# Layer 3 placed behind the last row group, and gathers marked so that a row number out of range is no error

### What does this kernel compute?

```python
e = jnp.stack([tbl_0[ids[:, 0]], tbl_1[ids[:, 1]], ..., tbl_25[ids[:, 25]]], axis=1)   # tables of 1000 to 125000 rows x 128
combined = jnp.concatenate([dense[:, None, :], e], axis=1)                             # 2048 x 27 x 128
interactions = jnp.einsum('bfd,bgd->bfg', combined, combined)
z = jnp.concatenate([dense, interactions[:, iu, ju]], axis=1)                          # upper triangle, 351 pairs
h = jnp.concatenate([z, dense], axis=1)
h = jnp.maximum(h @ W_top1 + b_top1, 0.0)    # 607 x 512
h = jnp.maximum(h @ W_top2 + b_top2, 0.0)    # 512 x 256
y = h @ W_top3                               # 256 x 1
```

### What does the change do?

Five edits. The gathers carry `oob_is_err=False`. Layer 3 of block n-1 is issued behind the transposes of group 4, no longer ahead of them. Of the second half, VectorE copies groups 1 and 2 in place of 1 and 3, and ScalarE copies 0, 3 and 4 in place of 0, 2 and 4, with the copy of y behind group 4. The rounding of z stands ahead of the fourth lookup copy, no longer behind it. The first load of one-hot ids is issued by the SyncE queue ahead of the first table loads, no longer by the ScalarE queue.

```diff
--- before.py
+++ after.py
@@ -35,7 +35,7 @@
 OH_BASE = 1 + N_ROWS
 
 
-ON_DVE = [(1, 1), (1, 3)]
+ON_DVE = [(1, 1), (1, 2)]
 X_DVE = len(ON_DVE)
 X_ACT = 2 * XB - X_DVE
 
@@ -305,6 +305,7 @@
                 sp.dma_start(y[:, bass.ds(n * BLOCK, BLOCK)], y_row).then_inc(y_out, 16)
 
             sp.dma_start(idx[:, 0:2, :], idx_rows[:, 0:2, :]).then_inc(idx_ready[0], 16)
+            load_ids(sp, 0, 0)
             load_item(0)
             load_item(1)
             load_ids(sp, 1, 0)
@@ -379,6 +380,7 @@
                         nc.gpsimd.indirect_dma_start(
                             out=rows[:, j, at, :], out_offset=None, in_=tables[ROW_FEATS[at] - 1],
                             in_offset=bass.IndirectOffsetOnAxis(ap=idx[:, i, at:at + 1], axis=0),
+                            oob_is_err=False,
                         ).then_inc(rows_ready[j][g], 16)
 
             pool.wait_ge(z_low_ready, BLOCKS)
@@ -543,12 +545,10 @@
                 transpose_rows(n, 1, 1)
                 with pe.If(n > 0):
                     layer2(n)
-                for g in range(2, 4):
+                for g in range(2, XB):
                     transpose_rows(n, 1, g)
                 with pe.If(n > 0):
                     layer3(n)
-                for g in range(4, XB):
-                    transpose_rows(n, 1, g)
                 interactions(n, 1)
 
             pe.wait_ge(consts_ready, 2 + len(row_id))
@@ -625,22 +625,19 @@
                 act.wait_ge(gram_done, n * 4)
                 dense_to_xt(n)
                 for g in range(OB):
-                    lookups_to_xt(n, g)
                     if g == 3:
                         round_z(n - 1)
-                    if g < XB:
-                        rows_to_xt(n, 0, g)
+                    lookups_to_xt(n, g)
+                    rows_to_xt(n, 0, g)
                 round_h1(n - 1, 0)
                 rows_to_xt(n, 1, 0)
                 round_h1(n - 1, 1)
                 round_dense(n)
                 relu_h2(n - 1)
-                rows_to_xt(n, 1, 2)
+                rows_to_xt(n, 1, 3)
+                rows_to_xt(n, 1, 4)
                 copy_y(n - 1)
-                if XB > 4:
-                    rows_to_xt(n, 1, 4)
-
-            load_ids(act, 0, 0)
+
             for i in range(len(TABLE_ITEMS)):
                 round_item(i)
                 if i == 3:
@@ -662,7 +659,7 @@
             rows_to_xt(0, 1, 0)
             for i in range(len(TABLE_ITEMS), len(ITEMS)):
                 round_item(i)
-            rows_to_xt(0, 1, 2)
+            rows_to_xt(0, 1, 3)
             rows_to_xt(0, 1, 4)
             act.wait_ge(small_ready, 32)
             with act.Fori(1, BLOCKS) as n:
@@ -770,7 +767,7 @@
                 if more:
                     dense_low(n)
                     make_onehots(n + 1, AHEAD // 2, AHEAD)
-                rows_to_xt(n, 1, 3)
+                rows_to_xt(n, 1, 2)
                 for h in range(2):
                     g_from_psum(n, 1, h, not more)
 
@@ -801,8 +798,8 @@
             remainder(len(TABLE_ITEMS) + 1)
             g_from_psum(0, 0, 1)
             rows_to_xt(0, 1, 1)
+            rows_to_xt(0, 1, 2)
             remainder(len(TABLE_ITEMS) + 2)
-            rows_to_xt(0, 1, 3)
             dense_low(0)
             nc.vector.memset(zt_flat, 1.0).then_inc(z_low_ready, 1)
             make_onehots(1, AHEAD // 2, AHEAD)
```

### What does the profiler show before the change?

The page is one execution under the profiler, slowest core; times in us unless marked ns, Lnnn a source line. Parts: engine busy times, 40 slices in busy tenths (PEclk is TensorE's granted clock), DMA queues, the critical chain, the costliest instruction groups (busy, mean ns, idle before and its releaser), DMA issues.

```text
span 371.7 us, 14692 instructions
## 1 busy us (share of the span) xinstructions
PE 321.9 (87%) x6156; PEld 293.9 (79%) x6156; DVE 245.5 (66%) x677; ACT 106.6 (29%) x228; POOL 268.7 (72%) x287
## 2 busy tenths in 40 slices
PE   0877756999899989999699988999799987999797
PEld 0866646998699978998399976998699974999686
DVE  4889867975589286957279383984579482992221
ACT  2444510242223422241222421242222421333201
POOL 5877777777777777777777777777777777777720
PEclk9989969999999999999899999999999998999999
DMA  7999724462255324351244423452244522431320
GB/s 178 272 235 283 232 53 136 106 184 60 65 165 146 107 70 145 96 177 51 64 158 105 152 71 107 122 179 65 65 152 106 160 64 57 162 79 50 100 68 12
DMA packets 32275, 45.16 MB, mean 121 GB/s; under 512 B 19157, under 2 KB 22945, under 8 KB 32262
## 3 DMA queue, kind: packets, MB, share of 16 engines
q1 hardware_dynamic: 22798, 26.85, 24.1%
q0 software_dynamic: 8960, 17.97, 18.5%
q10 hardware_dynamic: 504, 0.17, 0.3%
HBM read 37.88 MB, written 7.09 MB: 121 GB/s over the span
## 4 chain that ended last, share of the span: by engine, by line
PE 53%; POOL 21%; issue 11%; DMA 7%; DVE 5%; ACT 2%; SPq 0%; ACTq 0%
POOL rows L379 21%; PE bank_oh L438 14%; PE bank_oh L439 13%; PE bank_c L421 9%; PE bank_x L403 6%; DMA stage<-tbl_dram 5%; DVE onehot L711 3%; DMA rows<-tbl_dram,idx 3%; PE bank_m L446 2%; PE bank_m L447 2%; PE bank_m L450 2%; PE bank_m L496 2%; DVE tab_low L690 2%; PE bank_x L521 1%; PE bank_oh L512 1%
## 5 line engine op out<-in xcount | busy, mean ns | idle before, releaser
L379 POOL DMA_INDIRECT rows<-tbl_dram,idx x272 | 263.0, 967 | 85.3 <-issue 80.1
L711 DVE TENSOR_SCALAR onehot<-ids_b,row_id 125x256 fp32r<-125x256 int32 x576 | 180.5, 388 | 8.7 <-PE bank_oh L439 5.3
L438 PE MATMUL bank_oh<-onehot,tab_high 125*128 125x256 f32 x576 | 150.9, 299 | 18.9 <-DVE tab_low L690 9.8
L439 PE MATMUL bank_oh<-onehot,tab_low 125*128 125x256 f32 x576 | 143.9, 286 | 0.0
L438 PEld LDWEIGHTS bank_oh<-onehot,tab_high 125*128 125x128 f32 x576 | 112.2, 195 | 25.6 <-issue 13.6
L439 PEld LDWEIGHTS bank_oh<-onehot,tab_low 125*128 125x128 f32 x576 | 112.6, 195 | 0.0
L421 PE MATMUL bank_c<-XT 128*27 128x27 f32 x4096 | 54.3, 194 | 17.4 <-issue 6.5
L421 PEld LDWEIGHTS bank_c<-XT 128*27 128x27 f32 x4096 | 45.6, 104 | 27.2 <-issue 24.8
L574 ACT COPY XT<-bank_oh 128x256 f32<-128x256 f32 (+1 forms) x80 | 31.6, 482 | 98.6 <-PE bank_oh L439 98.4
L403 PE MATMUL bank_x<-ident,rows 128*128 128x128 f32 x272 | 45.4, 287 | 10.5 <-DMA rows<-tbl_dram,idx 10.5
L722 DVE COPY stage<-bank_c 128x432 f32<-128x432 f32 x32 | 19.1, 603 | 42.6 <-PE bank_c L421 39.5
(11 more groups left out here) (56 smaller groups left out, 242.1 us busy)
## 6 DMA issues: line engine op xcount, KB each, us to landing
prods_dram<-stage SPq DMA_DIRECT2D x7, 864.0 KB
rows<-tbl_dram,idx POOLq DMA_INDIRECT x272, 2.7
ids_b<-ids_onehot_dram SPq DMA_DIRECT2D x8, 512.0 KB
stage<-tbl_dram SPq DMA_DIRECT2D x9, 448.0 KB
ids_b<-ids_onehot_dram SPq DMA_DIRECT2D x8, 384.0 KB
ids_b<-ids_onehot_dram SPq DMA_DIRECT2D x15, 128.0 KB, 3.2
stage<-prods_dram SPq DMA_DIRECT2D x56, 31.5 KB
xd_raw<-dense_t_dram SPq DMA_DIRECT2D x8, 128.0 KB
```

What stands on the lines that cost most here:

```text
L379: nc.gpsimd.indirect_dma_start(out=rows[:, j, at, :], out_offset=None, in_=tables[ROW_FEATS[at] - 1], in_offset=bass.IndirectOffsetOnAxis( ...
L438: nc.tensor.matmul(out, tab_high[0:KROWS, at, :], moving, start=(k == 0), stop=False)
L439: last = nc.tensor.matmul(out, tab_low[0:KROWS, at, :], moving, start=False, stop=(k == KTS[t] - 1))
L711: nc.vector.tensor_scalar(onehot[0:KROWS, at % OH_RING, :], ids_b[0:KROWS, t, :], row_id[KTS[t]][0:KROWS, k:k + 1], None, ALU.is_equal).th ...
```

### How long did it take before?

| | |
|---|---|
| median of 3 runs | 373.64 us |
| the profiled execution: its time, its span | 373.6 us, 371.7 us |
| PE (TensorE matmul) busy | 321.9 us (87%) |
| POOL (GpSimd) busy | 268.7 us (72%) |
| DVE (VectorE) busy | 245.5 us (66%) |
| ACT (ScalarE) busy | 106.6 us (29%) |
| granted TensorE clock, mean | 0.977 of full |
| first gather starts, last gather ends | 4.33 us, 349.95 us |
| first load of one-hot ids, issued by ACT's queue | from 0.75 us, for 0.42 us |
| chain that ended last | PE 53%, POOL 21%, issue 11%, DMA 7%, DVE 5% |

### Did it help?

The kernel now needs 0.89% less time.

The changed kernel takes 371.0 us (median of 8 runs, 369.71 to 372.2) against 373.69 us for the kernel before on the same chip (median of 8, 372.67 to 376.55). The ratio is 0.9911, 95% interval 0.9883 to 0.9939: faster by 0.9%, or 2.7 us.

A forecast was written before the change was run, and what follows sets the result against it. The prediction took GpSimd's gathers to bound the kernel: 263.0 + 85.3 = 348.3 us behind the first row numbers. With -0.1 us for the reordering and a most likely neutral flag, it forecast 373.4 us, range 366.5 to 376.0.

The forecast's parts named there:

- the likeliest case: Whole kernel: time within 0.5% of before, chance 0.62, with row addresses formed the same way, 0.94 us and a 0.3 gap.
- cheaper gathers by the flag: GpSimd's gathers: each 0.1 us shorter, 3.4 us a block, TensorE capping the gain at about 2 us in five blocks.
- GpSimd sets the pace: Main loop: 272 gathers of 967 ns plus 85.3 us of idle, nearly all issue gaps, 348.3 us end to end.
- The flag costs and saves nothing: GpSimd's gathers: row addresses most likely formed the same way, at 0.94 us and a gap of 0.3.
- Both of its ways out: Flag on the gathers: 0.1 us shorter each gives some 364 us; 0.05 us more on 272 gathers gives 387 us.
- All lie on TensorE's side of that: Blocks: moved layer 3, swapped copies and z rounding fall within TensorE's 3 to 4 us slack, shortening only the end.
- The first table loads are issued some 0.4 us later: Start of the kernel: later table loads, which TensorE makes good before GpSimd's pace takes over.
- The end of the loop: Behind the last gather: transpose at about 351.65, layer 3 to about 352.95 with the copy hidden below; gain 0.1 us.

### Why was the prediction right or wrong?

The prediction was 373.4 us, most likely within 0.5% of before; measured were 371.0 us, 0.9% faster. The range of 366.5 to 376.0 us held it, the likeliest case did not come. That the range held is luck: the only gain of this size that the prediction priced was cheaper gathers by the flag, and the gain came by ways that it did not name.

**The main cause.** The kernel runs at the pace of GpSimd's 272 gathers. A gather that starts while VectorE runs an operation with two inputs in SBUF is held until that operation is nearly over. The change rounds z earlier on ScalarE, so VectorE no longer waits for it, and its subtraction for the low part of z falls otherwise between the gathers: what they lose behind 60 us fell from 2.2 us to 1.1 us. This swap alone, put into the kernel before, gave a ratio of 0.9919, as much as the whole change; with it taken out of the changed kernel, the ratio went from 0.9911 to 0.9959, so about half of the gain was gone. The profiles before and after would by themselves give the larger share to the first gather, which starts 1.6 us earlier; but the changed kernel without the moved load, whose first gather starts at 4.88 us, was still at 0.9933. Over all kernels that were profiled, the swap is worth 0.8 to 2.0 us by the lengths of the gathers; the run with it alone gained 3.0 us (1.8 to 4.3), and what it gained beyond the gathers is not explained. That the collision is what counts, and not the order, is shown by the kernel before with nothing but VectorE's operations cut into pieces of 256 columns: 0.9919 for z alone, 0.9847 for all of them.

Layer 3 and the copies were not run alone. The kernel with z rounded early, layer 3, the copies and the flag, but without the moved load, was at 0.9933; z rounded early and nothing else gave 0.9919. So no gain of the other three shows beside that of z.

**GpSimd sets the pace: right.** Behind the wait for the first row numbers its idle time is the gap of 0.30 us in every kernel that ran, and the last gather's start decided the end: from it to the end of the span it is 22.3 to 22.9 us in all ten profiles.

**The flag costs and saves nothing: right**, and the run with it alone says so: 0.9997, median gather 944 ns before and after. The prediction had held this most likely. Both of its ways out, 364 us with cheaper gathers and 387 us with dearer ones, hung on the flag, and neither came.

**"All lie on TensorE's side of that": this step failed.** The prediction took the copies, layer 3 and the rounding of z for work that can shorten only what follows the last gather. The rounding of z also releases an operation of VectorE, and that one reaches GpSimd without any semaphore. The row was there: the 272 gathers take 263.0 us in sum, which is 6.2 us more than 272 times their median of 944 ns, and these lie in 15 gathers of 1.0 to 2.0 us. Reading the mean of 967 ns as the price of a gather hid it.

The Trainium skill, "SBUF — State Buffer", section "Who interferes with whom", says that a VectorE instruction with two SBUF inputs contends with a GpSimd instruction that reads SBUF. These traces agree in this: the gathers read their row numbers from SBUF, and they are long beside such subtractions. The page also says that whoever issues first gets the shared port pair for its whole instruction; for a gather that holds only one way here. In the kernel before the low part of z started at 80.98 us, 0.03 us behind the start of a gather of 0.94 us, and was not held: it ran its usual 0.96 us.

**"The first table loads are issued some 0.4 us later": this step left out the larger effect of the moved load.** The load of ids no longer moves its bytes while the first row numbers are on their way, and these land 1.7 us after their issue and not 3.3. The first gather starts at 2.71 us, not 4.33. What this is worth is less firm. With the load moved alone the time did not change (ratio 1.0001, up to 0.3% to either side), as gathers ahead of 60 us met more of VectorE's long operations (6.4 us lost, not 4.0). With ScalarE's load held back until the row numbers had landed, which also gave a first gather at 2.89 us, the ratio was 0.9941. The changed kernel without the moved load was at 0.9933, with it at 0.9911. The last two differ by 0.2%, with intervals that overlap; so it is worth something between nothing and 0.6%. How much the collisions of the start-up take back may decide it, which these single profiles do not show.

The Trainium skill, "DMA: Bandwidth & Descriptors", section "Queues, rings and completion order", says that each DMA engine goes round the queues that have work. The 1.7 and 3.3 us agree with that: a load on a second queue shares the engines with the one on the first.

**The end of the loop: a gain of 0.1 us was forecast**, from layer 3 below the last copy. The order came out as forecast, and the term was somewhat too small. The last transpose began 2.64 us behind the start of the last gather, as forecast (the prediction's 349.01 + 2.5 is 351.5 and not 351.6; its transpose at 351.65 us is what came). It then added up the lengths of transpose and layer 3, 0.33 + 0.95 us; their starts are 0.26 us apart, and the dot products start 0.74 us behind layer 3's. So with the clock at 1.00, in the changed kernel with the load of ids put back on ScalarE's queue, the dot products began 3.63 us behind the last gather's start, 0.4 us sooner than the 4.02 us of before. In the profiled execution of the changed kernel the clock stood at 0.50 from 350 to 352 us, layer 3 took 1.86 us in place of 1.02, and the dot products ended later, 7.42 us behind the last gather's start and not 7.19. The clock fell to 0.50 there in one kernel with the old order too (the flag alone) and in the changed kernel with z put back, so nothing shows that the change caused it. Either way this place is a small part of the 2.7 us.

What stays open: why the gathers ahead of 60 us lose 2.6 to 6.4 us from kernel to kernel. Even with the flag alone they lost 5.3 us, and 4.0 us without it, though the flag changes nothing in the order of the work. How the first loads land may decide it; each kernel was profiled once, so this is not shown.

### What carries over to other kernels?

Where one engine runs an unbroken stream of equal instructions and sets the pace, compare its mean with its median and look up what runs beside every long one: the time between them is lost without any wait in the profile. For gathers issued by GpSimd, keep VectorE's operations with two SBUF inputs short (pieces of 256 columns cost 0.14 us more for 768 and saved up to 0.5 us a block), or move them off the gathers' starts. And let the load that the pacing engine waits for travel alone: a load issued on another queue at the same moment made it land after 3.3 to 3.8 us and not 1.7 to 1.9, while the same load issued 0.46 us behind it on its own queue did not delay it. What that saves can be lost again, if the stream then meets more long operations.

### What did the runs show of the hardware that was not expected?

A gather held by the low part of z, of a table or of a weight ends 0.80 to 0.83 us behind the end of VectorE's operation, wherever in it it started: 123.32 behind 122.51 and 208.10 behind 207.28 in the kernel before, 56.62 behind 55.81 in the changed one, and 53.33 behind 52.51 with only the load of ids moved. Since a free gather takes 0.944 us, it is held only for what the operation still runs from some 0.13 us after the gather's start (an estimate, 0.944 - 0.81). A gather that has started at nearly the same time is not held at all: in the changed kernel the low part of z and a gather started at 203.89 and 203.90 us, the gather took 0.94 us, and the operation 1.00 us in place of 0.94 to 0.96. VectorE's single memset of 0.70 us at the start held a gather as well (56.30 us, 1.74 us long, in the kernel before, ends 0.95 us behind it), though the memset started at 56.39 us, 0.09 us behind the gather's start, while its subtractions for h, which read one input from PSUM, did not: one of 0.69 us started at 214.26 us, a gather at 214.65 us below it, and that took 0.94 us.
